# Time and channel mixing of one layer as a single block over two halves of the sequences

## The edit

`norm_stage` with `twice` works out the second norm's scale from the first one's variance, and no longer from a second pass over the data. Time mixing, second norm and channel mixing become one block, `mix_halves`. It works on two halves of the sequences (q: 8 sequences, both channel halves, 128 x 1024 elements), and each engine has a fixed order of work in which the halves alternate. The reciprocal of the denominator is made by ScalarE as exp(-ln(den)); the exponents are made from one difference with min and max; token mixing uses one difference of neighbouring tokens. Fewer PSUM banks serve each product. The removed functions are those shown above; the list of semaphores is left out.

```diff
--- before.py
+++ after.py
@@ -135,14 +135,13 @@
         def sem(name):
             return chip.sem(name + tag)
         stats, mv = sb("stats", [P, NT, 6]), sb("mv", [P, NT, 2])
-        var, std, rstd = sb("var", [P, NT]), sb("std", [P, NT]), sb("rstd", [P, NT])
+        var, std, rstd, again = [sb(n, [P, NT]) for n in ("var", "std", "rstd", "again")]
         z = sb("z", [P, NT, D]) if twice else y
         ps = [ctx.enter_context(nc.psum_tensor(f"tr{i}{tag}", [P, BANK], F32)) for i in range(4)]
         chain, var_ready, std_ready, y_ready = (
             sem("norm_" + n) for n in ("chain", "var_ready", "std_ready", "y_ready"))
         turned, loaded = sem("norm_turned"), sem("norm_loaded")
         block = ctx.enter_context(nc.Block())
-        rounds = [(x, y), (y, z)] if twice else [(x, y)]
 
         @block.sync
         def _(sp):
@@ -161,25 +160,33 @@
         @block.vector
         def _(dve):
             link = counted(dve, chain)
-            for k, (src, dst) in enumerate(rounds):
+            for n in range(NT):
+                link(nc.vector.bn_stats(stats[:, n, :], x[:, n, :]))
+            for n in range(NT):
+                link(nc.vector.bn_aggr(mv[:, n, :], stats[:, n, :]))
+            nc.vector.tensor_scalar_add(var[:, :], mv[:, :, 1], EPS_LN).then_inc(var_ready, 1)
+            dve.wait_ge(std_ready, 1)
+            link(nc.vector.reciprocal(rstd[:, :], std[:, :]))
+            if twice:
+                link(nc.vector.tensor_tensor(again[:, :], mv[:, :, 1], rstd[:, :], ALU.mult))
+                link(nc.vector.tensor_tensor(again[:, :], again[:, :], rstd[:, :], ALU.mult))
+                nc.vector.tensor_scalar_add(var[:, :], again[:, :], EPS_LN).then_inc(var_ready, 1)
+            for n in range(NT):
+                ins = nc.vector.tensor_scalar(y[:, n, :], x[:, n, :], mv[:, n, 0:1], rstd[:, n:n + 1],
+                                              ALU.subtract, ALU.mult)
+                if not twice:
+                    ins.then_inc(y_ready, 1)
+            if twice:
+                dve.wait_ge(std_ready, 2)
+                link(nc.vector.reciprocal(again[:, :], std[:, :]))
+                link(nc.vector.tensor_tensor(again[:, :], again[:, :], rstd[:, :], ALU.mult))
                 for n in range(NT):
-                    link(nc.vector.bn_stats(stats[:, n, :], src[:, n, :]))
-                for n in range(NT):
-                    link(nc.vector.bn_aggr(mv[:, n, :], stats[:, n, :]))
-                nc.vector.tensor_scalar_add(var[:, :], mv[:, :, 1], EPS_LN).then_inc(var_ready, 1)
-                dve.wait_ge(std_ready, k + 1)
-                link(nc.vector.reciprocal(rstd[:, :], std[:, :]))
-                for n in range(NT):
-                    ins = nc.vector.tensor_scalar(dst[:, n, :], src[:, n, :], mv[:, n, 0:1], rstd[:, n:n + 1],
-                                                  ALU.subtract, ALU.mult)
-                    if k == len(rounds) - 1:
-                        ins.then_inc(y_ready, 1)
-                    else:
-                        link(ins)
+                    nc.vector.tensor_scalar(z[:, n, :], x[:, n, :], mv[:, n, 0:1], again[:, n:n + 1],
+                                            ALU.subtract, ALU.mult).then_inc(y_ready, 1)
 
         @block.scalar
         def _(act):
-            for k in range(len(rounds)):
+            for k in range(2 if twice else 1):
                 act.wait_ge(var_ready, k + 1)
                 nc.scalar.activation(std[:, :], var[:, :], ACT.Sqrt).then_inc(std_ready, 1)
             if affine is not None and weights:
@@ -749,225 +756,386 @@
         def target(h, q):
             return shifted[:, h, NB // 2 * q:NB // 2 * q + NB // 2, 1:T + 1]
         norm_stage(nc, chip, chip.x, y, target, weights, affine=(cols["ln1_g"], cols["ln1_b"]), twice=True, tag=tag)
-        time_mix(nc, chip, y, shifted, mixes, cols["time_first"], wt, tag)
-        with nc.sbuf_tensor("z2" + tag, [P, NT, D], F32) as z:
-            norm_stage(nc, chip, y, z, target, [], affine=(cols["ln2_g"], cols["ln2_b"]), tag=tag + "2")
-        channel_mix(nc, chip, y, shifted, mixes, wt["Wr_c"], wkc, wvc, tag)
-
-
+        mix_halves(nc, chip, y, shifted, mixes, cols["time_first"], (cols["ln2_g"], cols["ln2_b"]), wt, wkc, wvc, tag)
+
+
+def mix_halves(nc, chip, y, shifted, mixes, first, ln2, wt, wkc, wvc, tag):
 
     EPS = 1e-8
+    FC = wvc.shape[1]
+    NH, TH = NB // 2, NT // 2
     with ExitStack() as ctx:
         def sb(name, shape, dt=F32):
             return ctx.enter_context(nc.sbuf_tensor(name + tag, shape, dt))
 
+        def pair(name, shape):
+            return [sb(f"{name}{q}", shape) for q in range(2)]
+
         def sem(name):
             return chip.sem(name + tag)
...
+        wide = [P, HALVES, BANK]
+        delta, restart = sb("delta", [P, HALVES, NH, T]), sb("restart", wide)
+        mixed = [[sb(f"mixed{q}{i}", wide) for i in range(3)] for q in range(2)]
+        k, v, r, den = pair("k", wide), pair("v", wide), pair("r", wide), pair("den", wide)
+        m, gap, e, s, d = pair("m", wide), pair("gap", wide), pair("e", wide), pair("s", wide), pair("d", wide)
+        a, b, e1, e2, aa = gap, e, s, m, d
+        pp = pair("pp", [P, HALVES, NH, T + 1])
+        z, stats, mv = sb("z2", [P, NT, D]), sb("stats2", [P, NT, 6]), sb("mv2", [P, NT, 2])
+        var, std, rstd = [sb(n, [P, NT]) for n in ("var2", "std2", "rstd2")]
+        hidden = sb("hidden", [P, FC, TOK])
+        gate = [mixed[q][2][:, :, :].rearrange("p h (n c) -> p (h n) c", c=D) for q in range(2)]
+        TM = [ctx.enter_context(nc.psum_tensor(f"tm{i}{tag}", wide, F32)) for i in range(2)]
+        CK = [ctx.enter_context(nc.psum_tensor(f"ck{i}{tag}", [P, BANK], F32)) for i in range(2)]
+        CV = ctx.enter_context(nc.psum_tensor("cv" + tag, [P, TH, D], F32))
+
...
         block = ctx.enter_context(nc.Block())
 
         def seq(t):
...
+            return t[:, :, :].rearrange("p h (b t) -> p h b t", t=T)
+
+        def runs(t):
+            return t[:, :, :].rearrange("p h (b t) -> p (h b) t", t=T)
+
+        def flat(t):
+            return t[:, :, :].rearrange("p h c -> p (h c)")
+
+        def states(q):
+            return pp[q][:, :, :, :].rearrange("p h b t -> p (h b) t")
+
+        def now(q):
+            return shifted[:, :, NH * q:NH * q + NH, 1:T + 1]
+
+        def before(q):
+            return shifted[:, :, NH * q:NH * q + NH, 0:T]
 
         @block.vector
         def _(dve):
             link = counted(dve, chain)
...
+
+            def difference(q):
+                link(nc.vector.tensor_tensor(delta[:, :, :, :], now(q), before(q), ALU.subtract))
+
+            def mix(q, i, out, ready):
+                for h in range(HALVES):
+                    nc.vector.scalar_tensor_tensor(seq(out)[:, h], delta[:, h], mixes[:, i, h:h + 1], before(q)[:, h],
+                                                   ALU.mult, ALU.add).then_inc(ready, 1)
+
+            def highest(q):
+                dve.wait_ge(k_kept, q + 1)
+                link(nc.vector.tensor_tensor_scan(flat(m[q]), flat(restart), flat(k[q]), NEG, ALU.add, ALU.max))
+
+            def differences(q):
+                nc.vector.tensor_tensor(flat(e[q]), flat(k[q]), flat(m[q]), ALU.subtract).then_inc(e_in, 1)
+                nc.vector.tensor_tensor(runs(gap[q])[:, :, 1:T], runs(m[q])[:, :, 0:T - 1], runs(m[q])[:, :, 1:T],
+                                        ALU.subtract).then_inc(gap_in, 1)
+
+            def sums(q):
+                dve.wait_ge(e_out, q + 1)
+                link(nc.vector.tensor_scalar_add(flat(e[q]), flat(e[q]), EPS))
+                dve.wait_ge(gap_out, q + 1)
+                nc.vector.tensor_tensor_scan(flat(s[q]), flat(gap[q]), flat(e[q]), 0.0, ALU.mult,
+                                             ALU.add).then_inc(s_in, 1)
+
+            def logs(q):
+                dve.wait_ge(s_out, q + 1)
+                link(nc.vector.tensor_tensor(states(q)[:, :, 1:T + 1], runs(s[q]), runs(m[q]), ALU.add))
+                link(nc.vector.tensor_tensor(runs(d[q]), states(q)[:, :, 0:T], runs(k[q]), ALU.subtract))
+
+            def exponents(q):
+                nc.vector.tensor_scalar(flat(a[q]), flat(d[q]), 0.0, None, ALU.min).then_inc(a_in, 1)
+                nc.vector.tensor_scalar(flat(b[q]), flat(d[q]), 0.0, None, ALU.max).then_inc(b_in, 1)
+                for t, f, ready in ((e1, ALU.min, e1_in), (e2, ALU.max, e2_in)):
+                    for h in range(HALVES):
+                        nc.vector.tensor_scalar(t[q][:, h, :], d[q][:, h, :], first[:, h:h + 1], 0.0, ALU.subtract,
+                                                f).then_inc(ready, 1)
+
+            def weighted(q):
+                dve.wait_ge(b_out, q + 1)
+                dve.wait_ge(v_kept, q + 1)
+                link(nc.vector.tensor_tensor(flat(b[q]), flat(b[q]), flat(v[q]), ALU.mult))
+
+            def denominators(q):
+                dve.wait_ge(e1_out, q + 1)
```

(314 more changed lines are left out.)

88 lines of the change are left out of this document (removed).

## What the kernel has to compute

```python
h = layer_norm(x, ln1_g, ln1_b)
k = time_shift(h, mix_k) @ Wk_t.T
v = time_shift(h, mix_v) @ Wv_t.T
r = sigmoid(time_shift(h, mix_r) @ Wr_t.T)
wkv_out, new_state = wkv(w, time_first, k, v)
x = x + r * wkv_out
h2 = layer_norm(x, ln2_g, ln2_b)
kc = time_shift(h2, cmix_k) @ Wk_c.T          # 256 -> 1024
rc = sigmoid(time_shift(h2, cmix_r) @ Wr_c.T)
vv = square(relu(kc)) @ Wv_c.T                # 1024 -> 256
x = x + rc * vv
# one step of wkv, over the 64 tokens
p = maximum(pp, u + kk); e1 = exp(pp - p); e2 = exp(u + kk - p)
out = (e1 * aa + e2 * vv) / (e1 + e2 + EPS_WKV)
p2 = maximum(pp, kk); e1b = exp(pp - p2); e2b = exp(kk - p2)
aa = e1b * aa + e2b * vv
pp = p2 + log(e1b + e2b + EPS_WKV)
```

## The kernel as it stood

| | |
|---|---|
| Median of 3 runs | 2418.93 us (2418.56 to 2421.49) |
| Profiled execution, and its span | 2415.2 us, 2413.3 us |
| Busy: TensorE, VectorE, ScalarE, GpSimd | 86%, 57%, 45%, 19% |
| Stage B in the span | 890.59 to 1096.28 us |
| of it: first norm | 890.59 to 912.50 us |
| time mixing | 912.50 to 1012.65 us |
| second norm | 1012.65 to 1024.51 us |
| channel mixing | 1024.51 to 1096.28 us |
| 950 to 1000 us: VectorE, ScalarE, TensorE busy | 47.64, 14.19, 1.94 us |
| granted TensorE clock, 950 to 1000 and 1000 to 1100 us | 0.50, 0.84 |

### Its profile

How to read it: one execution, slowest core, us unless ns; L and a number is a source line. 1 busy time by engine, 2 the same in 40 slices (tenths; PEclk the granted TensorE clock), 3 DMA queues, 4 the chain that set the end, 5 groups by cost and what they waited for, 6 DMA issues and landing times. The chain is left out here.

```text
span 2413.3 us, 60064 instructions
## 1 busy us (share of the span) xinstructions
PE 2071.1 (86%) x25136; PEld 1581.7 (66%) x25136; DVE 1375.8 (57%) x3565; ACT 1081.6 (45%) x2082; POOL 467.6 (19%) x377
## 2 busy tenths in 40 slices
PE   6899999999999954194998799999999999997874
PEld 3677777777777742163897477777777777774453
DVE  4566666666666657823312466666666666663685
ACT  1555555555455523221222355445555455542681
POOL 2311122211122000021000432233322233300010
PEclk9999999999999987596999799999999999996867
DMA  2111111111111010005131212111212111100000
GB/s 85 53 32 29 29 35 34 46 29 29 29 38 30 7 45 9 0 1 200 53 122 58 78 55 57 43 51 44 60 43 56 43 51 44 47 2 21 1 1 24
DMA packets 62413, 103.60 MB, mean 43 GB/s; under 512 B 15417, under 2 KB 30914, under 8 KB 62146
## 3 DMA queue, kind: packets, MB, share of 16 engines
q1 hardware_dynamic: 62146, 99.76, 13.9%
HBM read 98.70 MB, written 1.05 MB: 41 GB/s over the span
## 5 line engine op out<-in xcount | busy, mean ns | idle before, releaser
L621 DVE CUSTOM_DVE_ANT_0 maps_d<-scores_d,mask_scaled_d 128x512 f32<-128x512 f32 (+1 forms) x512 | 263.5, 571 | 212.3 <-PE scores_d L484 205.1
L621 DVE CUSTOM_DVE_ANT_0 maps_a<-scores_a,no_mask_a 128x512 f32<-128x512 f32 (+1 forms) x512 | 263.6, 571 | 208.8 <-PE scores_a L484 208.8
L494 PE MATMUL turn_d<-const,maps_d 128*128 128x128 f32 (+1 forms) x1664 | 259.3, 283 | 21.5 <-DVE mapsT_d L649 15.6
L494 PE MATMUL turn_a<-const,maps_a 128*128 128x128 f32 (+1 forms) x1664 | 258.9, 282 | 21.3 <-DVE mapsT_a L649 15.4
L494 PEld LDWEIGHTS turn_d<-const,maps_d 128*128 128x128 f32 (+1 forms) x1664 | 184.3, 142 | 79.4 <-issue 30.2
L494 PEld LDWEIGHTS turn_a<-const,maps_a 128*128 128x128 f32 (+1 forms) x1664 | 184.2, 142 | 79.2 <-issue 30.2
L573 ACT ACTIVATE mapsT_d<-turn_d 128x512 f32<-128x512 f32 x224 | 129.8, 595 | 230.9 <-PE turn_d L494 230.8
L573 ACT ACTIVATE mapsT_a<-turn_a 128x512 f32<-128x512 f32 x224 | 129.6, 595 | 231.2 <-PE turn_a L494 231.1
L578 ACT ACTIVATE maps_a<-maps_a,neg_max_a 128x1024 f32<-128x1024 f32 (+1 forms) x256 | 222.0, 952 | 1.9 <-DVE neg_max_a L628 1.9
L578 ACT ACTIVATE maps_d<-maps_d,neg_max_d 128x1024 f32<-128x1024 f32 (+1 forms) x256 | 221.9, 952 | 1.9 <-DVE neg_max_d L628 1.9
L649 DVE COPY mapsT_d<-turn_d 128x512 f32<-128x512 f32 x192 | 129.7, 685 | 75.8 <-PE turn_d L494 75.5
(11 more groups left out here) (383 smaller groups left out, 4417.6 us busy)
## 6 DMA issues: line engine op xcount, KB each, us to landing
raw_a<-in_ctxT SPq DMA_DIRECT2D x48, 512.0 KB, 3.7
raw_d<-in_ctxT SPq DMA_DIRECT2D x48, 512.0 KB, 3.7
w_c<-in_L_ffn_W SPq DMA_DIRECT2D x23, 1024.0 KB, 5.0
mask_scaled_d<-in_mask SPq DMA_DIRECT2D x32, 400.2 KB, 5.2
raw_a<-in_ctxT SPq DMA_DIRECT2D x16, 65.0 KB, 2.0
raw_d<-in_ctxT SPq DMA_DIRECT2D x16, 65.0 KB, 2.0
x<-in_x SPq DMA_DIRECT2D x1, 1024.0 KB, 5.6
Wk_c_b<-in_L_attn_Wk_c SPq DMA_DIRECT2D x1, 1024.0 KB, 7.6
```

The lines of the kernel that those rows point to most:

```text
L494: ins = nc.tensor.transpose(TP[at % 2][0:r, P * j:P * j + P], maps[g % 2][:, j, P * t:P * t + r], chip.ident)
L621: nc.vector.tensor_tensor_reduce(maps[b][:, j, cols], SC[j][:, 0:w], mf[m % 2][:, cols] if masked else none[:, 0:w], 1.0, NEG, ALU.add, AL ...
```

## Timing with the edit

Run time went down by 2.4%.

The changed kernel takes 2361.4 us (median of 4 runs, 2358.21 to 2364.48) beside 2418.74 us before: a ratio of 0.9762 (95% interval 0.9743 to 0.9781), 57.3 us less. The forecast was 2366 us, range 2352 to 2382.

The account below looks back on a forecast made before the run. One engine at a time was taken to pace the rewritten stage, VectorE then TensorE. The stage ending 55 us earlier gave 2418.9 - 55 = 2364 us; 2 us for semaphore hops and a cold TensorE made 2366 us, range 2352 to 2382.

Parts of the forecast that it names:

- one pace-setter at a time: Rewritten stage, 890.59 to 1096.28 us: VectorE sets the pace to 1029.01, then TensorE's channel products to 1093.59 us.
- dropping the first norm's second statistics pass: First norm: about 5.6 us of work goes, but only 1 us counted, as ScalarE waits for the last weight at about 908.
- both halves' outputs would be ready at 984 us: Recurrence: with VectorE's new order, both halves' outputs ready about 72 us after mixing starts, at 984 us instead of 1009.
- another 57 us from there: Tail after 984: second half's transposes, norm and mixing about 22 us, then 32.3 us of channel products, last additions ending near 1041.
- The rival: Channel products: TensorE stays at granted clock 0.50, 64.6 us take twice as long, costing 65 us, ending near 2430; slower 0.03.
- 1041 was forecast: End of the stage: VectorE's last additions were to end near 1041, the stage ending 55 us earlier.

## Afterwards

### Why the prediction was right

The main cause of the 57.3 us is that two engines that had set the RWKV stage's pace one after the other now work beside each other on two halves of the sequences, while VectorE's chain ahead of the last products became shorter. The stage lost 56.4 us. Its last stretch, in which TensorE's channel products set the pace, fell from 67.3 to 33.9 us, since half of the products had run earlier; the stretch from token mixing to the last outputs of the recurrence, which VectorE paces, fell from 96.6 to 76.4 us by less work and fewer waits. This is shown part by part, by undoing each alone in the changed kernel and reading the stage's length:

| Part undone | Stage longer by | Of it a last weight that came later | Kernel |
|---|---|---|---|
| channel products of the first half beside the second half's recurrence | 17.5 us | 1.8 us | 2379.67 us |
| reciprocal on ScalarE as exp(-ln) | 14.5 us | 0.2 us | 2376.28 us |
| VectorE alternating between the halves | 11.3 us | 0.7 us | 2373.7 us |
| the three, and the first norm's second statistics pass put back | 43.5 us | | 2403.2 us |

The other 12.9 of the 56.4 us stay when all four are undone. With them undone, 10.0 of these us lie between the recurrence's last outputs and the products, which start earlier because the first half is already normed and mixed, and 2.3 us in the recurrence. VectorE's work is 11.1 us less there, most of it in the exponents (about 15 to about 9 us) and in the additions of the residual to x (5.8 to 2.4 us). No run separates these leaner operations from the single block and the split into halves.

Point by point:

- That the stage before has one pace-setter at a time, VectorE to about 1029 us of the span and then TensorE, was right. Putting the two 6.55 us reciprocals back on VectorE made the stretch to the second half's outputs 12.0 us longer, for 11.6 us more VectorE work, though ScalarE had 8 us less to do. Putting the first half's products behind the recurrence made the part after the recurrence's last outputs 23.1 us longer.
- That dropping the first norm's second statistics pass (5.6 us) would show as only 1 us, because ScalarE waits for the last weight there, was right in kind: ScalarE's scale and bias are now released by the last weight's DMA, at 907.86 us. The gain was 2.0 us in this trace, and 0.2 us in another run with the same norm, in which the weight came later.
- That both halves' outputs would be ready at 984 us, 72 us after token mixing starts, was 3.3 us too early (987.3, after 76.4 us). The term was mis-sized because it kept the durations of the kernel before beside the overlapped products. Five VectorE operations with two inputs in SBUF took about 1.9 us instead of 1.22 while GpSimd squared the first half's tiles, and VectorE waited 3.09 us for an exponential that ScalarE did behind a relu. With the products moved behind, the recurrence took 69.1 us.
- That the stage would need another 57 us from there (22 us of transposes, norm and mixing, half of the 64.6 us of products, and the last additions) was 4.0 us too long; it took 53.0. The second half's up products started at 1006.39 us, 19.1 us after its outputs, and ended with the down products at 1037.56; TensorE was busy for 19.09 of the 19.1 us, mostly with the first half's gate and down products. The two errors cancelled, which is luck, and the stage ended at 1040.3 us where 1041 was forecast.
- The rival, that scattered work would keep TensorE at half its clock for all its products, did not come about, but its beginning did. TensorE was busy for 3.87 of the 16.2 us up to 968.5 us, at a granted clock of 0.50; in the first 5.5 us of the first half's up products the clock was 0.56, and from 974 us on it was 1.00. Over the stage it rose from 0.73 to 0.82. The first half's up products ran in 11.61 + 5.42 us, with a pause of about 1 us between them, against 13.90 us for the second half's. Not all of the 3 us between them is hidden: the relu that stood ahead of the exponential VectorE waited for had itself waited 2.37 us for the first of these products, whose four instructions took about 3.8 us and would have taken 1.7 at the second half's 0.43 us each (an estimate from these rows).

### What to carry to other kernels

Where two engines set the pace one after the other, cut the work into halves that do not depend on each other and let the second half's part on the first engine run beside the first half's part on the other; 23 us left the tail here for 6.6 us lost to it in the recurrence. Read a gain stretch by stretch, by the engine that sets the pace in each: 22.2 of the 29.8 us by which VectorE's idle time fell lay where TensorE set the pace. Moving work to an engine with slack and filling waits added up here: less what later weights put in, the parts come to 42.7 us alone and 43.5 together. When work of one half is put into an engine's fixed order ahead of the other half's, look at what it waits for, since that wait is passed on (here 3.09 us). Before dropping work at the head of a stage, look at which load the next step waits for: of 5.6 us dropped, 2.0 or less showed.

### What the runs showed of the hardware

VectorE and GpSimd slowed each other where VectorE's operation had two inputs in SBUF. In the changed kernel (timeline):

```profile
975.18 2.28 DVE L876 TENSOR_TENSOR_SCAN d_b<-gap_b,e_b 128x1024 f32<-128x1024 f32 x1
...
975.33 4.95 POOL L1145 TENSOR_TENSOR hidden_b<-hidden_b 128x512 f32<-128x512 f32 x2 [1.26 <-ACT hidden_b L1093]
...
977.50 1.88 DVE L880 TENSOR_TENSOR m_b<-m_b,v_b 128x1024 f32<-128x1024 f32 x1
...
979.41 1.93 DVE L881 TENSOR_TENSOR s_b<-s_b,d_b 128x1008 f32<-128x1008 f32 x1
...
981.04 9.10 POOL L1145 TENSOR_TENSOR hidden_b<-hidden_b 128x512 f32<-128x512 f32 x5 [0.76 <-ACT hidden_b L1093]
981.38 1.93 DVE L883 TENSOR_TENSOR m_b<-m_b,s_b 128x1008 f32<-128x1008 f32 x1
```

The same operations with the channel products moved behind the recurrence, so that GpSimd was idle:

```profile
977.19 1.23 DVE L880 TENSOR_TENSOR m_b<-m_b,v_b 128x1024 f32<-128x1024 f32 x1
...
978.45 1.21 DVE L881 TENSOR_TENSOR s_b<-s_b,d_b 128x1008 f32<-128x1008 f32 x1
979.69 1.21 DVE L883 TENSOR_TENSOR m_b<-m_b,s_b 128x1008 f32<-128x1008 f32 x1
```

And with the reciprocal back on VectorE (one input), beside GpSimd's squares:

```profile
983.73 6.55 DVE L873 RECIPROCAL den_b<-den_b 128x1024 f32<-128x1024 f32 x1
...
985.70 1.04 POOL L1141 TENSOR_TENSOR hidden_b<-hidden_b 128x512 f32<-128x512 f32 x1 [0.68 <-ACT hidden_b L1093]
...
990.85 6.35 POOL L1141 TENSOR_TENSOR hidden_b<-hidden_b 128x512 f32<-128x512 f32 x3 [0.68 <-ACT hidden_b L1093]
...
994.38 1.93 DVE L882 TENSOR_TENSOR s_b<-s_b,d_b 128x1008 f32<-128x1008 f32 x1
```

A square takes 1.04 us beside the reciprocal, which itself keeps its 6.55 us, and 2.1 us (6.35 / 3) beside the two-input operations that follow, which take 1.9 us instead of 1.2. The Trainium skill, "SBUF — State Buffer", section "Who interferes with whom", says that a VectorE instruction with two SBUF inputs contends with a GpSimd instruction that reads SBUF, and one with a single input, outside its two-port modes, does not; these traces agree, with 1.9 against 1.2 us for the first and an unchanged 6.55 us for the second.

Which of the two pays is not always the same. The scan above, with two inputs from SBUF, began 0.15 us ahead of a square and kept its 2.28 us, and the two squares took 2.5 us each (4.95 / 2). With the halves in turn, where the square had begun 0.71 us ahead of the scan, the scan took 3.13 us:

```profile
983.95 1.70 POOL L1147 TENSOR_TENSOR hidden_b<-hidden_b 128x512 f32<-128x512 f32 x1 [0.39 <-ACT hidden_b L1093]
...
984.66 3.13 DVE L876 TENSOR_TENSOR_SCAN d_b<-gap_b,e_b 128x1024 f32<-128x1024 f32 x1
```

ScalarE loaded a function table of 1.28 us between the Ln and the Exp of the same tile, and 15 tables in the stage where it had loaded 9. The loads around the denominator cost the path nothing in this trace, since VectorE did not wait for the denominator in either half. The Trainium skill, "ScalarE: Activation LUTs", section "What ACT_TABLE_LOAD costs", adds a drain of about 1.38 us to a load of 1.283 us; this trace has the load's 1.28 us and no drain beside it, since the Exp starts at 946.09 us, 1.31 us after the Ln's end at 943.72 + 1.06 = 944.78.
